# Rebuilding the front of a six-layer block: the order of the key chunks, the value chunks and the first layer norms

**Profile.** One profiled execution on the slowest core, in us unless ns is written; L12 is line 12 of the kernel. 1 busy time (PEld: TensorE's weight loads), 2 busy tenths in 40 slices (PEclk: granted clock), 3 DMA queues, 4 the chain that ended last, 5 costly groups with the idle time before them and its releaser, 6 DMA issues.

```text
span 209.9 us, 4811 instructions
## 1 busy us (share of the span) xinstructions
PE 190.1 (91%) x1884; PEld 119.9 (57%) x1888; DVE 148.6 (71%) x356; ACT 124.7 (59%) x206; POOL 40.4 (19%) x113
## 2 busy tenths in 40 slices
PE   4998999898889999899999999999999999978983
PEld 4656697688557443455555555555556456435553
DVE  2376745779755469989999999999998134675561
ACT  2036443555515232788888998888889943235440
POOL 5000531606030201111111111111112014910200
PEclk9999999999999999999999999999999999999999
DMA  5999999202688840007061615100000000000001
GB/s 121 387 329 322 410 410 402 86 0 60 241 172 150 155 136 11 3 0 151 6 137 16 130 23 119 37 3 0 3 3 2 3 0 0 0 3 0 3 0 28
DMA packets 6607, 21.32 MB, mean 102 GB/s; under 512 B 1196, under 2 KB 2220, under 8 KB 5548
## 3 DMA queue, kind: packets, MB, share of 16 engines
q1 hardware_dynamic: 6008, 19.98, 33.7%
q10 hardware_dynamic: 576, 1.02, 1.4%
HBM read 17.72 MB, written 3.28 MB: 100 GB/s over the span
## 4 chain that ended last, share of the span: by engine, by line
PE 69%; DVE 14%; issue 9%; POOL 3%; ACT 2%; DMA 1%; DVEq 0%; POOLq 0%; ACTq 0%
PE psum L1139 64%; DVE pmx L974 8%; PE psum L1187 1%; POOL kparts L385 1%; DMA x<-in_x 1%; DVE kparts L758 1%; PE psum L1145 1%; POOL rstd L365 1%; POOL PT L397 1%; DVE h L727 1%; DVE kres L751 1%; DVE ctxT L1033 1%; PE psum L1651 1%; PE psum L1520 0%; ACT PT L639 0%
## 5 line engine op out<-in xcount | busy, mean ns | idle before, releaser
L974 DVE TENSOR_REDUCE pmx<-psum 128x1 f32<-128x512 f32 x128 | 80.7, 683 | 7.6 <-PE psum L1139 7.4
L619 ACT ACTIVATE PT<-psum 128x1024 f32<-128x1024 f32 x64 | 64.0, 1025 | 6.5 <-PE psum L1139 4.1
L1139 PE MATMUL psum<-kst,qs 51*128 51x512 bf16 x128 | 40.7, 383 | 5.0 <-DVE pmx L974 4.8
L1139 PE MATMUL psum<-qs,kst 51*128 51x128 bf16 x512 | 38.5, 218 | 0.1
L1139 PE MATMUL psum<-PT,vext 128*32 128x256 f32 x512 | 38.0, 388 | 0.0
L1139 PEld LDWEIGHTS psum<-qs,kst 51*128 51x128 bf16 x512 | 26.3, 94 | 2.0 <-ACT PT L619 1.0
L1139 PEld LDWEIGHTS psum<-kst,qs 51*128 51x128 bf16 x128 | 11.8, 93 | 23.6 <-DVE pmx L974 12.2
L417 POOL CAST mt<-nmx 128x2 bf16<-128x2 f32 x16 | 3.1, 193 | 77.3 <-DVE nmx L968 77.3
L1139 PE MATMUL psum<-sel,identb 128*128 128x512 bf16 (+1 forms) x74 | 16.4, 332 | 0.3 <-issue 0.2
L1139 PEld LDWEIGHTS psum<-PT,vext 128*32 128x32 f32 x512 | 11.5, 108 | 6.8 <-ACT PT L619 0.5
L385 POOL TENSOR_TENSOR kparts<-kres,kparts 128x512 bf16<-128x512 f32 x8 | 9.4, 1175 | 28.4 <-DVE kparts L758 28.4
(11 more groups left out here) (234 smaller groups left out, 284.9 us busy)
## 6 DMA issues: line engine op xcount, KB each, us to landing
k_stack_dram<-kparts SPq DMA_DIRECT2D x6, 512.0 KB, 6.3
kst<-k_stack_dram SPq DMA_DIRECT2D x16, 192.0 KB
ctxT<-in_ctxT SPq DMA_DIRECT2D x4, 512.0 KB, 6.5
kst<-in_mask SPq DMA_DIRECT2D x2, 1024.0 KB, 12.5
kst<-k_stack_dram SPq DMA_DIRECT2D x16, 128.0 KB
kst<-k_stack_dram SPq DMA_DIRECT2D x16, 64.0 KB
wG<-in_wG SPq DMA_DIRECT2D x1, 772.0 KB, 16.0
sel<-in_sel SPq DMA_DIRECT2D x1, 768.0 KB, 9.6
```

What stands on the lines that cost most here:

```text
L619: act.activation(pt_ring[:, n % 4, :], bank(2 + 2 * (n % 2), 2), ACT.Exp, scale=DH ** -0.5).then_inc(sem("p3"), 1)
L974: v.tensor_reduce(pmx[:, u % 4, e, c:c + 1], ring_ps("tile", m), AX.X, ALU.max).then_inc(sem("s_red"), 1)
L1139: return pe.matmul(o, lhsT, rhs, start=start, stop=stop, **kw)
```

**Old kernel.**

| what | us |
|---|---|
| median of three runs | 211.41 |
| the profiled execution, its own time | 211.7 |
| its span | 209.9 |
| TensorE busy in the span | 190.1 (91%) |
| VectorE busy | 148.6 (71%) |
| ScalarE busy | 124.7 (59%) |
| first MATMUL of kst and qs, start of the wide attention's scores | 74.69 |

**Computes.**

```python
x = x + _L0_xattn_ref(_layernorm(x, axis=-1), ctx_1024, ...)   # scores against 2,048 rows, softmax, c2q, q2c, x @ W_l.T
x = x + _L0_attn_ref(_layernorm(x, axis=-1), ...)   # rope, indexer scores, top 32 of 128 keys, attention
x = x + _L0_ffn_ref(_layernorm(x, axis=-1), ...)    # 512 wide, gelu, top 2 of 8 experts as a weight
x = x + _L1_xattn_ref(_layernorm(x, axis=-1), ctx_1024, ctx_1024, mask, ...)  # the wide attention, 2,048 keys
x = x + _L1_attn_ref(_layernorm(x, axis=-1), ...)
x = x + _L1_ffn_ref(_layernorm(x, axis=-1), ...)
```

**Patch.**

- First part: the transposes start one score chunk earlier. ON_ACT says which PT0 copies ScalarE makes (chunks 0, 3, 5, 7). The weighing swaps its operands, so c2q comes out transposed and unscaled. Its two transposes go, the projection of x and x4T has its own PSUM piece, and 1/den is applied when x[1] is formed, one batch after the other. Three key chunks stand ahead of x[1] on TensorE instead of five, and two residues ahead of it on VectorE instead of four.
- Keys: chunks 2 to 5 have their residues on VectorE right behind the layer norm. Chunks 6 and 7 leave VectorE: ScalarE writes the full key (`kfull`), GpSimd subtracts, ScalarE casts the middle part between the softmax and the copies of PmT and aT, GpSimd subtracts again.
- Both rotations are made by ScalarE and GpSimd. V and the bias of x[2] move on VectorE behind the last `nmx1`.
- Values: chunk 0 stands behind the logits, 1 and 2 ahead of the transposes of layer norm 2, 3 to 5 ahead of those of layer norm 3, 6 and 7 behind the query. They take the place of most `awake` matmuls there.
- Layer norms 1, 2 and 3 are taken batch by batch (`ln_stats_of`, `ln_power_of`, `ln_apply_of`, `ln_turn_of`).

```diff
...
 UNITS = B * G
 STEPS = 4 * UNITS
-V_BANK = (1, 0, 0, 1, 0, 1, 0, 1)
+V_BANK = (2, 0, 2, 0, 1, 0, 1, 0)
+K_BANK = (6, 7, 6, 7, 0, 1, 0, 1)
+K_RES = 6
+ON_ACT = (0, 3, 5, 7)
+LN_AT = (0, 1, 3, 5, 7, 9)
 S_FILL = 14
...
-            for i in range(4):
+            key_lo(0)
+            key_lo(1)
+            ln_power_of(1, 0)
+            ln_power_of(1, 1)
+            for i in range(2, K_RES):
                 key_lo(i)
-            ln_power(1)
-            for i in range(4, 8):
-                key_lo(i)
...
-            ln_power(2)
+            for i, (dst, ta, tb) in enumerate(((qr, t1, t2), (kr, t3, t4))):
+                for j, (t, tab) in enumerate(((ta, "cos"), (tb, "sin"))):
+                    pool.wait_ge(sem("qk_b"), 2 * i + j + 1)
+                    pool.tensor_tensor(t.rearrange("p (b s) -> p b s", b=B), t.rearrange("p (b s) -> p b s", b=B),
+                                       w("cst", tab).unsqueeze(1).to_broadcast([128, B, S]), ALU.mult).then_inc(
+                        sem("qk_turn"), 1)
+                pool.wait_ge(sem("qk_turn"), 2 * i + 2)
+                pool.tensor_tensor(dst, ta, tb, ALU.add).then_inc(sem("qk_rotated"), 1)
+            for i in range(K_RES, 8):
+                b, k = i // 4, (i % 4) * 512
+                pool.wait_ge(sem("k_full"), i - K_RES + 1)
+                pool.tensor_tensor(kfull[:, i - K_RES, :], kfull[:, i - K_RES, :], kparts[:, b, 0, k:k + 512],
+                                   ALU.subtract).then_inc(sem("k_rest"), 1)
+            for i in range(K_RES, 8):
+                b, k = i // 4, (i % 4) * 512
+                pool.wait_ge(sem("k_mid_act"), i - K_RES + 1)
+                pool.tensor_tensor(kparts[:, b, 2, k:k + 512], kfull[:, i - K_RES, :], kparts[:, b, 1, k:k + 512],
+                                   ALU.subtract).then_inc(sem("k_lo"), 1)
+            for b in range(B):
+                ln_power_of(2, b)
+            for b in range(B):
+                ln_power_of(3, b)
...
             probs0(0)
+            turned0(0)
             probs0(1)
-            turned0(0, 1)
...
             act.activation(brow[:, :], erow[:, :], ACT.Copy, scale=rsm[:, 2:3]).then_inc(sem("brow"), 1)
-            turned0(0, 3)
-            key_hi(2)
-            key_hi(3)
-            turned0(1, 1)
+            c2q_turned(0)
+            turned0(5)
...
+            act.wait_ge(sem("ld_wB"), 16)
+            key_hi(0)
+            turned0(7)
+            key_hi(1)
+            c2q_turned(1)
+            for i in range(2, 5):
                 key_hi(i)
...
-            value_out(0)
-            ln_turned(1, bank(4)[:, 0:256])
-            value_out(1)
-            act.wait_ge(sem("iq_ps"), 1)
+            ln_turned_of(1, 0, bank(5)[:, 0:128])
+            ln_turned_of(1, 1, bank(4)[:, 0:128])
...
+            key_hi(5)
...
+            for i, (ta, tb, name) in enumerate(((t1, t2, "bq"), (t3, t4, "bk"))):
+                act.wait_ge(sem("qk_ps"), i + 1)
+                for j, (t, bias) in enumerate(((ta, name), (tb, name + "s"))):
+                    act.activation(t, bank(6 + i)[:, 256 * j:256 * j + 256], ACT.Identity,
+                                   bias=w("wC", bias)).then_inc(sem("qk_b"), 1)
+                key_hi(K_RES + i)
+                key_full(K_RES + i)
             for b in range(B):
                 act.wait_ge(sem("nmx1"), b + 1)
                 act.activation(Pm[:, b, :], lg[:, b, :], ACT.Exp, bias=nmx1[:, b:b + 1],
                                accum_out=den1[:, b:b + 1]).then_inc(sem("probs"), 1)
+            key_mid(K_RES)
+            act.wait_ge(sem("turn_ps"), 1)
+            act.activation(PmT, bank(0)[:, 0:256], ACT.Copy).then_inc(sem("turned"), 1)
+            key_mid(K_RES + 1)
             act.wait_ge(sem("turn_ps"), 2)
-            act.activation(PmT, bank(0)[:, 0:256], ACT.Copy).then_inc(sem("turned"), 1)
-            act.wait_ge(sem("turn_ps"), 3)
             act.activation(aT, bank(1)[:, 0:256], ACT.Copy).then_inc(sem("turned"), 1)
...
             act.preload_act_table(ACT.Gelu_apprx_tanh)
-            ln_turned(2, bank(4)[:, 0:256])
+            for i in range(3):
+                value_out(i)
+            ln_turned_of(2, 0, bank(4)[:, 0:128])
+            ln_turned_of(2, 1, bank(3)[:, 256:384])
...
-            turned(0, 0)
+            turned(1)
+            turned(2)
...
-            key_rest(0)
...
-            key_rest(1)
-            key_rest(2)
-            turned(1, 0)
+            turned(4)
...
-            key_rest(3)
...
-            c2q_out(0)
+            product(0)
             v.wait_ge(sem("q2c_ps"), 1)
...
+            turned(6)
+            v.wait_ge(sem("ld_wB"), 16)
+            key_rest(0)
+            key_rest(1)
             v.wait_ge(sem("xb"), 1)
+            v.wait_ge(sem("part0_ps"), 2)
+            link(v.tensor_tensor(XB[0][:, :, :], XB[0][:, :, :],
+                                 bank(4)[:, 256:512].rearrange("p (b d) -> p b d", b=B), ALU.add))
+            link(v.scalar_tensor_tensor(X[1][:, 0, :], bank(5)[:, 256:384], rden0[:, 0:1], XB[0][:, 0, :],
+                                        ALU.mult, ALU.add))
+            product(1)
+            ln_stats_of(1, 0)
             v.wait_ge(sem("part_ps"), 1)
-            v.tensor_tensor(X[1][:, :, :], XB[0][:, :, :],
-                            PS[:, :].rearrange("p (k n) -> p k n", n=512)[:, 2:5:2, 256:384],
-                            ALU.add).then_inc(sem("x_ready"), 1)
+            v.scalar_tensor_tensor(X[1][:, 1, :], bank(2)[:, 256:384], rden0[:, 1:2], XB[0][:, 1, :],
+                                   ALU.mult, ALU.add).then_inc(sem("x_ready"), 1)
             v.wait_ge(sem("x_ready"), 1)
-            ln_stats(1)
-            key_res(4)
-            ln_apply(1)
...
-            key_rest(5)
-            with_bias(1, "a0_bo")
-            key_rest(6)
+            ln_stats_of(1, 1)
+            ln_apply_of(1, 0)
+            ln_apply_of(1, 1)
+            for i in range(2, K_RES):
+                key_rest(i)
...
-            v.wait_ge(sem("ld_cst"), 16)
-            v.wait_ge(sem("qk_ps"), 1)
-            rotate(qr, bank(0), w("wC", "bq"), w("wC", "bqs"), t1, t2, w("cst", "cos"), w("cst", "sin"), "rotated")
...
-            v.tensor_tensor(V, bank(4)[:, 0:256].rearrange("p (b d) -> p b d", b=B),
-                            row("a0_bv").unsqueeze(1).to_broadcast([128, B, D]), ALU.add).then_inc(sem("V"), 1)
...
-            key_rest(7)
...
+            v.wait_ge(sem("iw_ps"), 2)
+            v.tensor_tensor(V, bank(4)[:, 0:256].rearrange("p (b d) -> p b d", b=B),
+                            row("a0_bv").unsqueeze(1).to_broadcast([128, B, D]), ALU.add).then_inc(sem("V"), 1)
+            with_bias(1, "a0_bo")
...
                                        XB[1][:, b, :], ALU.mult, ALU.add).then_inc(sem("x_ready"), 1)
-            v.wait_ge(sem("x_ready"), 3)
-            ln_stats(2)
-            ln_apply(2)
+                v.wait_ge(sem("x_ready"), 2 + b)
+                ln_stats_of(2, b)
+            for b in range(B):
+                ln_apply_of(2, b)
             v.wait_ge(sem("flag_ps"), 1)
...
-            ln_stats(3)
+                v.wait_ge(sem("x_ready"), 4 + b)
+                ln_stats_of(3, b)
+            for b in range(B):
+                ln_apply_of(3, b)
             with_bias(3, "x1_bo")
-            ln_apply(3)
...
-            for j in range(4):
+            for j in range(3):
                 scores0(1, j)
-            turn_p(0, 0)
-            turn_p(0, 1)
-            turn_p(0, 2)
-            weigh(0, 0)
+            turn_p(0)
+            scores0(1, 3)
+            turn_p(1)
+            weigh(0)
+            turn_p(2)
             pe.wait_ge(sem("rowmax"), 1)
+            pe.transpose(bank(3)[0:B, 256:384], rowmax[:, :], ident).then_inc(sem("rm_ps"), 1)
+            weigh(1)
+            turn_p(3)
+            weigh(2)
+            turn_p(4)
+            weigh(3)
+            pe.wait_ge(sem("brow"), 1)
             pe.wait_ge(sem("probs"), 2)
-            pe.transpose(bank(4)[0:B, 0:128], rowmax[:, :], ident).then_inc(sem("rm_ps"), 1)
-            pe.wait_ge(sem("ld_wB"), 16)
-            keys(0)
-            weigh(0, 1)
-            turn_p(0, 3)
-            keys(1)
-            weigh(0, 2)
-            keys(2)
-            turn_p(1, 0)
-            weigh(0, 3)
-            pe.wait_ge(sem("brow"), 1)
             pe.transpose(bank(4)[:, 128:128 + B], brow[:, :], ident[0:B, 0:B]).then_inc(sem("batt_ps"), 1)
-            keys(3)
-            turn_p(1, 1)
-            weigh(1, 0)
+            turn_p(5)
+            weigh(4)
...
-            turn_p(1, 2)
-            weigh(1, 1)
-            turn_p(1, 3)
-            weigh(1, 2)
-            weigh(1, 3)
...
-            for b in range(B):
-                pe.wait_ge(sem("c2q"), b + 1)
-                ins = pe.transpose(bank(5)[:, 256 + 128 * b:384 + 128 * b], c2q[:, b, :], ident)
-            ins.then_inc(sem("turn_ps"), 1)
-            keys(4)
```

(220 more changed lines are left out.)

127 lines of the change are left out of this document (41 added, 86 removed).

**After the run.** Change in run time: +0.41%.

The changed kernel took 212.40 us (median of 20 runs, 211.29 to 213.64) against 211.42 us before (median of 20, 210.99 to 212.03): ratio 1.0041, 95% interval 1.0026 to 1.0056. It is slower by about 0.9 us, where a gain of 5.4 us was forecast. The profiled execution took 211.85 us, with a span of 210.1 us beside 209.9 us.

What follows compares the result with a forecast made beforehand. One dependent chain over all engines, slowed by key and value work, was taken to bound the stretch up to 74.7 us. Terms: 2.6 + 1.6 + 0.6 + 1.4 - 0.3 - 0.5 = 5.4 us, giving 206.0 us, range 204.3 to 208.6.

Steps and rivals of the forecast that it cites:

- The chain up to the index projections: Front, up to the first projection behind layer norm 1: x[1] 2.6 us earlier, then 1.6 us from layer norm 1.
- TensorE's wait of 0.99 us ahead of the first weighing: TensorE waiting for VectorE's first copy: should go, with an earlier first transpose and ScalarE taking its copy.
- From x[1] to the first projection: Layer norm 1 and its transpose: 4.9 us falls to about 3.3 by batch without the values, 1.6 us won.
- From there to the end of the top 32: First projection to end of top 32: about 0.6 us from VectorE's work, 1.4 us from the residue moved out.
- less VectorE work: Before the top 32 ends: VectorE loses the rotation and V but takes four residues first, about 0.6 us gained.
- the residue taken out of the middle: The residue at 47.23, with the 0.35 us before it, leaves the middle: 1.4 us gained.
- That the logits arrive about as VectorE is done: Logits, ended at 52.65 by TensorE before, now come over GpSimd and should arrive about when VectorE is done.
- What is given back: Chunk 6 and 7 casts delay PmT by 0.3 us; moved value chunks eat layer norms 2 and 3's gain plus 0.5.
- Later stacked keys as the way to slower: Late low key parts delay stacked loads, first scores ending about 212.8 us; expected at 58 to 60; slower 0.05.

**Why the prediction was wrong.**

The main cause of the measured outcome is the work that the change gave to GpSimd in the middle of the front: both rotations and the residues of key chunks 6 and 7 (the first subtraction of each). Beside it, VectorE's own instructions take longer. It costs about 4.3 us, give or take 1: with that work cut to one column the kernel took 208.27 us, ratio 0.9839 to the kernel before, in place of 212.40 us, ratio 1.0041. A second cause, TensorE's fallen clock, costs about 1.4 us, and the two overlap. Point by point:

**The chain up to the index projections: right in size.** x[1] was forecast 2.6 us earlier and came 2.24 us earlier (34.68 to 32.44). The forecast took TensorE's wait of 0.99 us ahead of the first weighing away; a wait of 0.71 us for the context rows, whose load now ends last there, took its place. That is more than the 0.36 us missing, so the other terms brought more than forecast, and the total is close partly by luck. From x[1] to the first projection 1.6 us were forecast and 1.73 were won (4.94 to 3.21 us). Up to 35.65 us the kernel is 3.97 us ahead.

**From there to the end of the top 32: this is the step that failed.** The prediction gave 0.6 us for less VectorE work and 1.4 us for the residue taken out of the middle, 2.0 together. The stretch went from 13.03 to 15.20 us, 2.17 longer, a miss of 4.2. VectorE had fewer instructions there, as said. But the eight that weigh the index scores grew from 2.15 to 6.93 us, since GpSimd ran tensor operations from 40.33 to 48.30 with hardly a gap. That one engine's work stretched the other's is shown by moving the start of GpSimd's rotations behind those eight, nothing else: the six two-input combinations went from 5.12 to 1.66 us. With the work itself cut, the eight took 2.98 us and the stretch 11.24, 1.79 us shorter than before: nearly the 2.0 forecast. So the gain was there, and GpSimd took it back.

The prediction had priced GpSimd only by when its logits would be ready. It never asked what VectorE would be doing meanwhile, though the casts in the kernel before already showed it. The first of these ran alone, the second beside GpSimd's subtraction from 37.95 to 39.11:

```profile
23.62 0.43 DVE L758 CAST kparts<-kres 128x512 bf16<-128x512 f32 x1
38.57 0.83 DVE L758 CAST kparts<-kres 128x512 bf16<-128x512 f32 x1
```

Three such casts stand on the way to the weighing in the changed kernel (36.39, 37.91 and 39.42), each 0.82 to 0.83 us beside a subtraction, about 1.2 us more than three alone. No run took that away, so what it costs the whole is not shown.

The Trainium skill says on its page "SBUF — State Buffer", section "Who interferes with whom", that a VectorE instruction with two SBUF inputs (in the rows, tiles other than psum) contends with a GpSimd instruction that reads SBUF, and that the ports which the two engines share are "an exclusive lock". The traces agree: the six combinations took 0.81 to 1.24 us each, against 0.35 alone, and they start and end in step with GpSimd's operations of 0.7 to 1.2 us. By the same section a VectorE instruction with one SBUF input, outside the two-port modes, does not contend. That agrees too: the searches of the top 32, whose instructions each search one 128x128 tile, took 3.71 us in the kernel before, where GpSimd worked beside them for 3.3 us, and 3.70 us after, where it did so for 1.1 us.

**That the logits arrive about as VectorE is done: true only because both were in each other's way.** GpSimd's last sum ended at 45.98, and VectorE came for the logits at 50.85. With the rotations moved behind the weighing, VectorE waited 2.19 us for them, TensorE's clock fell further (0.69 and 0.50 in the two stretches where it had been 0.81 and 0.62), and only 0.8 us of the whole was won (211.75 us). So the rotations are not merely in a bad place. They take 4.4 us of GpSimd, more than the 3.7 us of searches that could hide them.

**What is given back: mis-sized, 0.8 us forecast and 1.95 measured.** From the first step after the top 32 to x[2] 0.98 us were lost, where the mask conversion grew from 2.36 to 3.32 us beside GpSimd's second subtractions and x[2] waited 0.30 us more for TensorE, then at its lower clock. In the kernel with GpSimd's other work cut these stayed: the conversion still took 3.32 us, and x[2] followed it at once (52.81 and 52.86), so their cost is still in the 208.27 us and was not measured alone. From x[2] to the feed-forward's first matmul it was 0.45, and from x[3] to the first score 0.52. The last is once more VectorE beside GpSimd: a MEMSET that used to stand well ahead of that norm, at 59.97, now runs beside the second half of layer norm 3, which takes 0.94 us where the first half takes 0.34. That is read from the trace alone; no run moved the MEMSET. A term was missing from the sum, TensorE's clock. With five value chunks moved away and the logits and the top 32 late by GpSimd's work, TensorE idled 2.76 and 3.47 us around the logits, where it had idled 0.73 and 0.49 before. Its granted clock fell from 1.00 to 0.81 and then 0.62 over the next stretches, between its levels of 2.4 and 1.2 GHz, and a value chunk went from 0.97 to 1.92 us. Filler matmuls in those two gaps, and nothing else, brought 212.40 to 210.96 us (ratio 1.0041 to 0.9977). The Trainium skill's page "TensorE: Matmul & The Clock Gate", section "What's actually happening", says that "the default state is throttled, and activity releases the throttle"; the traces agree, 1.00 with the filler and 0.62 without.

**The sum.** Forecast: 5.4 us won. Traced: 2.24 + 1.73 - 2.17 - 1.95 = -0.15 us at the first score (74.69 to 74.84). The medians stand 0.98 us apart; the profiled execution of the changed kernel, 211.85 us, is among its quicker ones. With filler matmuls all runs lie within 0.6 us, without them within 2.35. But the mean clock of an execution does not tell quick from slow in the changed kernel: eleven executions at 0.983 or 0.984 took 211.29 to 213.64 us, nine at 0.974 or 0.976 took 212.08 to 212.69. So why they differ, and where the other 0.8 us of the medians lie, stays open.

**Later stacked keys as the way to slower: rightly held unlikely.** They were issued at 64.73, not at the 58 to 60 forecast, 7.6 us later than before. They still bound nothing; with the front 3.4 us shorter, in the kernel with GpSimd's work cut, the first score at 71.47 did not wait for them either.

Between the 206.0 us forecast and the 212.40 measured lie 6.4 us. Cutting GpSimd's work gave back about 4.3 of them, filling TensorE's idle time about 1.4. The two overlap: with GpSimd's work cut, TensorE's two gaps shrank to 1.32 and 2.23 us and its clock there rose to 0.90 and 0.82. Both removed at once was not tried. The nearest to it is one of the four executions with GpSimd's work cut, whose mean clock was 0.999: it took 206.84 us.

**What to carry to other kernels.**

Work moved to GpSimd is not off the path only because nobody waits for its result. Ask which VectorE instructions will run beside it, and whether they have two SBUF inputs or are SBUF casts; in a profile the cost is a longer instruction, with no wait in front. And work taken out of a wait can be what kept TensorE's clock up (1.00 before, 0.81 and 0.62 after): where the work that filled an idle stretch is moved, look at the idle time that stays behind.

**What the runs showed of the hardware that was not expected.**

- VectorE's combination of two 128x128 f32 tiles: 0.35 us alone, 0.81 to 1.24 us beside GpSimd's products. A TENSOR_SCALAR from SBUF to SBUF went from 0.34 to 0.94 us beside a MEMSET of 0.95 us, which only writes.
- The stretch went both ways: GpSimd's two subtractions at 53.61, 1.16 us each elsewhere, took 3.98 us together beside VectorE's mask conversion, itself 3.32 in place of 2.36.
- One kernel's executions can differ by what the clock did. With GpSimd's rotations moved, two runs at a mean clock of 0.992 took 209.86 and 210.20 us, and the eight at 0.976 took 211.38 to 212.52 us. In the changed kernel itself the mean clock did not sort them: at 0.983 or 0.984 they took 211.29 to 213.64 us.
